# The node stage of layer 0 fused into the table stage of layer 1, and queries of blocks 8 to 24 made in the edge stage

**Profile.** One profiled execution on the slowest core, in us unless ns is written; L12 is line 12 of the kernel. 1 busy time (PEld: TensorE's weight loads), 2 busy tenths in 40 slices (PEclk: granted clock), 3 DMA queues, 4 the chain that ended last, 5 costly groups with the idle time before them and its releaser, 6 DMA issues. The chain is left out here.

```text
span 4620.6 us, 126359 instructions
## 1 busy us (share of the span) xinstructions
PE 3745.0 (81%) x28362; PEld 3392.2 (73%) x28362; DVE 3492.0 (76%) x12314; ACT 3171.3 (69%) x7476; POOL 3116.6 (67%) x3276
## 2 busy tenths in 40 slices
PE   8878788888878878878797887888788778878887
PEld 7667777777777777777686777777777777777777
DVE  6467777777777778877864877777777777777787
ACT  3367777777777777777334777777777777777774
POOL 0277777777777777777203777777777777777773
PEclk9899999989999999999898999999999999898998
DMA  8766666666666666666267676666666666666662
GB/s 277 256 189 195 197 195 196 191 197 197 192 197 199 198 195 193 194 196 198 61 240 240 188 199 195 194 193 197 196 193 192 197 193 191 197 191 191 197 198 64
DMA packets 742449, 896.01 MB, mean 194 GB/s; under 512 B 120563, under 2 KB 597809, under 8 KB 741554
## 3 DMA queue, kind: packets, MB, share of 16 engines
q1 hardware_dynamic: 585009, 463.76, 32.6%
q0 software_dynamic: 154752, 422.78, 32.5%
q10 hardware_dynamic: 1792, 0.10, 0.0%
HBM read 794.81 MB, written 91.36 MB: 192 GB/s over the span
## 5 line engine op out<-in xcount | busy, mean ns | idle before, releaser
L805 POOL DMA_INDIRECT edge_kv<-kv_table,edge_ix x3224 | 3065.3, 951 | 1186.3 <-issue 916.4
L935 PE MATMUL bank<-edge_onehot,edge_msg 128*128 128x128 f32 x6464 | 944.0, 299 | 196.0 <-DVE edge_msg L1010 195.1
L1019 DVE TENSOR_TENSOR acc<-acc,bank 128x128 f32 x3232 | 918.1, 284 | 208.1 <-PE bank L940 64.9
L823 ACT ACTIVATE edge_dist<-ramp,edge_ix 128x128 bf16<-128x128 f32 x3232 | 1020.9, 388 | 0.0
L935 PEld LDWEIGHTS bank<-edge_onehot,edge_msg 128*128 128x128 f32 x6464 | 845.7, 208 | 225.0 <-issue 106.2
L904 PE MATMUL bank<-edge_spread,edge_qw 128*128 128x128 f32 x6464 | 916.5, 287 | 24.9 <-DMA edge_qw<-queries 23.4
L849 ACT ACTIVATE edge_qe<-bank 128x512 f32<-128x512 f32 x808 | 475.5, 589 | 649.0 <-PE bank L904 636.8
L922 PE MATMUL bank<-edge_prod,head_sum 128*128 128x128 f32 x6464 | 913.1, 292 | 0.3
L904 PEld LDWEIGHTS bank<-edge_spread,edge_qw 128*128 128x128 f32 x6464 | 829.1, 201 | 43.5 <-ACT edge_spread L837 24.1
L922 PEld LDWEIGHTS bank<-edge_prod,head_sum 128*128 128x128 f32 x6464 | 818.0, 202 | 18.2 <-DVE edge_prod L1003 0.7
L914 PE MATMUL bank<-ident,edge_kv 128*128 128x128 f32 x3232 | 524.8, 287 | 257.0 <-DMA edge_kv<-kv_table,edge_ix 255.5
(11 more groups left out here) (144 smaller groups left out, 3417.5 us busy)
## 6 DMA issues: line engine op xcount, KB each, us to landing
edge_qw<-queries SPq DMA_DIRECT2D x3232, 64.0 KB
edge_pl<-places SPq DMA_DIRECT2D x202, 512.0 KB
kv_table<-tab_rows SPq DMA_DIRECT2D x100, 768.0 KB, 3.9
edge_kv<-kv_table,edge_ix POOLq DMA_INDIRECT x3224
edge_em<-edge_masks SPq DMA_DIRECT2D x202, 192.5 KB
queries<-tab_q_rows SPq DMA_DIRECT2D x50, 128.0 KB, 3.4
edge_tm<-tile_masks SPq DMA_DIRECT2D x202, 4.0 KB
acc<-in_x SPq DMA_DIRECT2D x6, 512.0 KB, 5.8
```

The source lines that it names most:

```text
L805: pool.indirect_dma_start(kv[ch.tri][:, j, :], None, table[:, :], bass.IndirectOffsetOnAxis(ap=ix[ch.tri][:, j:j + 1], axis=0)).then_inc(s ...
L823: last = a.activation(dist[q % 2][:, k, :], ramp[:, :], ACT.Abs, bias=rel[:, j:j + 1], scale=-1.0)
L935: last = t_.matmul(ag_ps[q % 2][:, k * TE:(k + 1) * TE], msg[:, q * QT + k, :], onehot[ch.par][:, q * QT + k, :], start=True, stop=True)
L1019: v.tensor_tensor(acc[:, bass.ds(at[j], TE)], acc[:, bass.ds(at[j], TE)], ag_ps[q % 2][:, k * TE:(k + 1) * TE], ALU.add).then_inc(s["added ...
```

**Starting point.**

| what | value |
|---|---|
| time, median of 3 | 4627.58 us (4622.19 to 4630.4) |
| profiled execution | 4622.32 us, span 4620.6 us, mean granted clock 0.928 |
| PE / DVE / ACT / POOL busy, share of the span | 81% / 76% / 69% / 67% |
| first projection of layer 0, and its first gather | 14.3 us, 206.2 us |
| first product (L1003) and first messages (L1010) of layer 0 | 214.6 us, 262.2 us |
| node stage of layer 0, first mask to last renewal | 2272.2 to 2306.6 us |
| last projection of layer 1, and its first gather | 2473.9 us, 2484.4 us |
| first product and first messages of layer 1 | 2492.9 us, 2540.2 us |

**Reference program.**

```python
N, D, H, HD = (6250, 128, 8, 16)          # nodes, features, heads, features of a head
NT, ET, L = (3, 6, 2)                     # node types, edge types, layers
def typed_linear(x, tids, W):
    out = jnp.zeros((x.shape[0], W.shape[-1]), x.dtype)
    for t in range(W.shape[0]):
        out = out + jnp.where((tids == t)[:, None], x @ W[t], 0.0)
    return out

def hgt_layer(x, ntype, src, dst, etype, Wk, Wq, Wv, Wa, pri, Watt, Wmsg, skip):
    k = typed_linear(x, ntype, Wk).reshape(n, H, HD)
    q = typed_linear(x, ntype, Wq).reshape(n, H, HD)
    v = typed_linear(x, ntype, Wv).reshape(n, H, HD)
    k_e, q_e, v_e = (k[src], q[dst], v[src])
    ...                                    # kw = k_e @ Watt[etype], mv = v_e @ Wmsg[etype], by head
    a = jnp.sum(kw * q_e, axis=-1) * pri.T[etype] / SQRT_D
    ...                                    # attn = softmax of a over the edges of each dst
    h = jax.ops.segment_sum(mv * attn, dst, num_segments=n)
    h = typed_linear(h, ntype, Wa)
    alpha = jax.nn.sigmoid(skip)[ntype][:, None]
    return h * alpha + x * (1.0 - alpha)
...
out = _layernorm(x + layers(x), axis=-1)
```

**Modification.**

- `node_out` is gone. In the table stage of layer 1, `mask_h`, `mix` and `renew` do its work block by block, three blocks ahead of the projections, the first three while the weights are loaded. `acc` is cleared block by block.
- The table stage makes queries for blocks 0 to 7 only. Those of blocks 8 to 24, and the scaling of the features of these blocks by 1 - alpha, stand at the head of the edge stage (`late_mask`, `late_scale`, `late_query`, `late_out`), ahead of the first product on VectorE and of the first spreading on TensorE. Their scratch is the third buffer of gathered rows, so the gathers of chunk 2 wait for them, and so do the query loads of chunk 1.
- From block 8 the keys and values of block b + 1 are projected between the transforms of block b, with `kv_ps` and `kv_t` doubled.

Cut to its core:

```diff
--- before.py
+++ after.py
...
-            if l < L - 1:
-                node_out(nc, l, out_sems, banks, x_t, acc, ntype_b, w_h)
-            else:
+                  head_rep, head_exp, head_sum, lane, table, queries, places, edge_masks, tile_masks, x_t, ntype_b, rest, Wq)
+            if l == L - 1:
                 node_rows(nc, out_sems, banks, x_t, acc, ntype_b, ident, w_h, x, out)
 
 
...
-        kv_t = sb("kv_t", [P, 2, NB])
+        kv_t = [sb(f"kv_t{i}", [P, 2, NB]) for i in range(2)]
...
+        w_next = sb("w_next", [P, NT, D]) if l > 0 else w_h
+        masked_h = [sb(f"masked_h{i}", [P, NT, NB]) for i in range(2)] if l > 0 else None
+        kv_ps, q_ps, tab_ps, mix_ps = banks[0:2], banks[1], banks[2:6], banks[6:8]
...
@@ -535,7 +539,11 @@
                     prep.pool_first(pool)
                     prep.pool_rest(pool)
                     pool.wait_ge(prep.turned, TURN_AT["x", NT_GROUPS - 1] + 1)
-                pool.memset(acc[:, :], 0.0).then_inc(s["acc_zero"], 1)
+                    pool.memset(acc[:, :], 0.0).then_inc(s["acc_zero"], 1)
+                else:
+                    for b in range(NBLK):
+                        pool.wait_ge(s["cols_masked"], (b + 1) * NT)
+                        pool.memset(acc[:, b * NB:(b + 1) * NB], 0.0).then_inc(s["acc_zero"], 1)
...
+                def mask_h(b):
+                    if b >= 2:
+                        dve.wait_ge(s["mixed"], b - 1)
+                    for t in range(NT):
+                        v.scalar_tensor_tensor(masked_h[b % 2][:, t, :], ntype_b[:, b * NB:(b + 1) * NB], float(t), acc[:, b * NB:(b + 1) * NB],
+                                               ALU.is_equal, ALU.mult).then_inc(s["cols_masked"], 1)
+
+                def renew(b):
+                    dve.wait_ge(s["mixed"], b + 1)
+                    v.tensor_tensor(x_t[:, b * NB:(b + 1) * NB], x_t[:, b * NB:(b + 1) * NB], mix_ps[b % 2][:, 0:NB], ALU.add).then_inc(s["x_new"], 1)
...
-                mask(0)
+                if l > 0:
+                    mask_h(0)
+                    mask_h(1)
+                    for b in range(3):
+                        renew(b)
+                        mask_h(b + 2)
+                        if b == 1:
+                            mask(0)
+                else:
...
                 for b in range(NBLK):
                     evac(b, 0)
-                    evac(b, 1)
-                    if prep and b in CASTS:
-                        prep.cast(dve, CASTS[b])
-                    scale(b)
-                    if b + 2 < NBLK:
+                    if b < QB:
+                        if l > 0:
+                            renew(b + 3)
+                            mask_h(b + 5)
+                        evac(b, 1)
+                        if prep and b in CASTS:
+                            prep.cast(dve, CASTS[b])
+                        scale(b)
                         mask(b + 2)
-                    if b >= 4:
+                        if b >= 4:
+                            next(more, None)
+                    else:
+                        if prep and b in CASTS:
+                            prep.cast(dve, CASTS[b])
+                        if b + 2 < NBLK:
+                            mask(b + 2)
+                        if l > 0 and b + 3 < NBLK:
+                            renew(b + 3)
+                        evac(b, 1)
+                        if l > 0 and b + 5 < NBLK:
+                            mask_h(b + 5)
                         next(more, None)
+                if l > 0:
+                    dve.wait_ge(s["mixed"], NBLK)
+                    gate_weights()
...
-                def project(b):
-
-                    pe.wait_ge(s["masked"], (blocks(b) + 1) * NT)
-                    if blocks(b) > 0:
-                        pe.wait_ge(s["kv_sb"], blocks(b))
-                    for i, w in enumerate((wk, wv)):
-                        for t in range(NT):
-                            last = t_.matmul(kv_ps[:, i * NB:(i + 1) * NB], w[:, t, :], masked[b % 2][:, t, :], start=(t == 0), stop=(t == NT - 1))
-                    last.then_inc(s["tables_kv"], 1)
+                if l == 0:
+                    pe.wait_ge(s["w_in"], 16 * loads * (l + 1))
+
+                def mix(b):
+                    if b >= 2:
+                        pe.wait_ge(s["x_new"], b - 1)
+                    for t in range(NT):
+                        pe.wait_ge(s["cols_masked"], b * NT + t + 1)
+                        last = t_.matmul(mix_ps[b % 2][:, 0:NB], w_h[:, t, :], masked_h[b % 2][:, t, :], start=(t == 0), stop=(t == NT - 1))
+                    last.then_inc(s["mixed"], 1)
+
+                def project(b, kv):
+
+                    if kv == 0:
+                        pe.wait_ge(s["masked"], (blocks(b) + 1) * NT)
+                        before = blocks(b) - (1 if b > QB else 0)
+                        if before > 0:
+                            pe.wait_ge(s["kv_sb"], before)
+                    at = b % 2 if b >= QB else 0
+                    if kv == 0 and b == QB + 1:
+                        pe.wait_ge(s["q_sb"], (l + 1) * QB)
+                    for t in range(NT):
+                        last = t_.matmul(kv_ps[at][:, kv * NB:(kv + 1) * NB], (wk, wv)[kv][:, t, :], masked[b % 2][:, t, :], start=(t == 0), stop=(t == NT - 1))
+                    if kv == 1:
+                        last.then_inc(s["tables_kv"], 1)
...
+                    pe.wait_ge(s["w_in"], 16 * loads * (l + 1))
+                for b in range(QB):
+                    project(b, 0)
+                    project(b, 1)
                     if prep:
                         prep.turn(pe, b)
+                    if l > 0:
+                        mix(b + 3)
                     query(b, 0)
                     transform(b, 0)
                     query(b, 1)
+                    transform(b, 1)
+                project(QB, 0)
+                project(QB, 1)
+                for b in range(QB, NBLK):
+                    if prep:
+                        prep.turn(pe, b)
+                    if l > 0 and b + 3 < NBLK:
+                        mix(b + 3)
+                    if b + 1 < NBLK:
+                        project(b + 1, 0)
+                    transform(b, 0)
+                    if b + 1 < NBLK:
+                        project(b + 1, 1)
                     transform(b, 1)
 
             @block.scalar
...
+                    act.wait_ge(s["kvq_done"], l * QB + b + 1)
+                    wait(act, s["query_out"], (l * QB + b) * 16)
                     a.activation(q_rows[:, :, :], q_ps[:, 0:2 * D].rearrange("p (i f) -> p i f", i=2), ACT.Copy).then_inc(s["q_sb"], 1)
+                    evac(b, 1)
+                projected(QB)
+                for b in range(QB, NBLK):
+                    if prep:
+                        prep.put_back(act, b)
+                    evac(b, 0)
+                    if b + 1 < NBLK:
+                        projected(b + 1)
                     evac(b, 1)
 
...
+        spare = kv[2][:, :, :].rearrange("p j f -> p (j f)")
+        late_wq = spare[:, 0:NT * D].rearrange("p (t n) -> p t n", t=NT)
+        late_rows = [spare[:, (3 + 2 * i) * D:(5 + 2 * i) * D].rearrange("p (i f) -> p i f", i=2) for i in range(2)]
+        late_masked = [spare[:, 7 * D + i * NT * NB:7 * D + (i + 1) * NT * NB].rearrange("p (t n) -> p t n", t=NT) for i in range(4)]
+        late = list(range(QB, NBLK))
+
+        def late_before(b):
+            return l * len(late) + (b - QB)
+
         def scores_t(ch):
             return chunk_ps[ch.par][:, 0:P]
...
                     p, was = ch.par, ch.before(2)
+                    if not ch.before(1):
+                        sp.dma_start(late_wq, Wq[l].rearrange("t k n -> k t n")).then_inc(s["late_wq"], 16)
+                    elif not ch.before(2):
+                        for i in range(2):
+                            sp.wait_ge(s["late_out"][i], 16 * ((late_before(NBLK) + 1 - (i + QB) % 2) // 2))
...
+                    if isinstance(ch.turn, int) and ch.c == 2:
+                        pool.wait_ge(s["late_scaled"], late_before(NBLK) * NT)
+                        for i in range(2):
+                            pool.wait_ge(s["late_out"][i], 16 * ((late_before(NBLK) + 1 - (i + QB) % 2) // 2))
                     pool.nop(nofuse=True)
...
+
+                def late_out(b):
+                    n = late_before(b)
+                    act.wait_ge(s["late_mm"], n + 1)
+                    i = n % 2
+                    wait(act, s["late_out"][i], 16 * (n // 2))
+                    a.activation(late_rows[i], ag_ps[i][:, 0:2 * D].rearrange("p (i f) -> p i f", i=2), ACT.Copy).then_inc(s["late_sb"], 1)
+                    act.wait_ge(s["late_sb"], n + 1)
+                    act.dma_start(queries[b * NB:(b + 1) * NB, :].rearrange("(i p) f -> p i f", p=P), late_rows[i]).then_inc(s["late_out"][i], 16)
 
...
+                        for b in late:
+                            late_out(b)
```

(109 more changed lines are left out.)

32 lines of the change are left out of this document (16 added, 16 removed).

**After the run.** Run time went down by 0.73%.

The kernel with the change took 4589.66 us (median of 4, 4586.85 to 4593.21) and the one before 4625.96 us: a ratio of 0.9927, 95% interval 0.9914 to 0.9939, or some 34 us less (the two medians are 36.3 us apart). 4601 us were predicted, with a range of 4580 to 4622.

The account below looks back on a forecast made before the run. TensorE was taken to bound the table stages and GpSimd's gathers the edge stages. The terms, -32 (layer 1), -21 (layer 0) and +26 (edge starts), summed to -27 us: 4601 us, range 4580 to 4622.

Parts of the forecast that it names:

- What bounds the kernel: Table stages: TensorE, busy 20.00 of 20 us and 29.90 of 30; edge stages: 3,224 gathers, 951 ns each.
- Layer 1, from the node stage to the first gather: Layer 1's node and table stages: fusion 4.5 us less a start cost, queries of 17 blocks 30 us; 32 us less together.
- Layer 0, 21 us less predicted: Layer 0's table stage: the same 30 us of queries leave, but stores then need over 300 GB/s; 21 us less.
- The start of the edge stages: Head of each edge stage: late VectorE work delays first messages, GpSimd stalls 13 us for chunk 3's buffer; 26 in all.
- The way to a slower kernel: Edge stages: late queries at half clock hold each by 32 us, layer 0 gains nothing; about 4660 us, chance 0.09.

Follow-up runs that it names:

- the fusion alone: Against the kernel before: node products moved into layer 1's table loop, all 25 blocks' queries kept in the table stage, no projections ahead; ratio 0.9973, median 4609.96 us.

**Why the prediction was right, and which steps of it missed.**

The main cause of the measured 34 us: from block 8 on, the query products left the table stages, where TensorE sets the pace, and the projections of the next block took their place between the two halves of the transforms. With the node products moved into the loop and nothing else changed, a block of layer 1 took 7.66 us (6.45 before, without them) and the kernel 12 us less than before; with the queries gone and the projections in their place a block takes 6.00 us and the kernel 34 us less. With the queries gone but the two transforms side by side, a block took 6.99 us, and only 7 us of the 34 were left, or 11 where the projections were still made a block ahead.

The second cause is the fusion. In layer 1 the first transforms now come 12.6 us behind the first mask of the node products, where it was 47.9, and that frees more than the products take in the loop. The two need each other: with the queries moved and the projections ahead, but the node stage left to itself, the kernel took only 8 us less than before, and layer 1's blocks waited more for the table's stores (32.3 us in total on ScalarE and VectorE, from 2300 to 2465 us, against 15.9 us with the whole change).

- **What bounds the kernel: right.** TensorE was the limit of the table stages and GpSimd's stream of gathers that of the edge stages. The stream ran at some 20 us a chunk in every kernel once the start was over, and the gains of the table stages reached the end of the kernel but for what the starts took back.
- **Layer 1, from the node stage to the first gather, 32 us less predicted: measured 34.1.** The sum was right, its two terms were not. The reasoning had the node products stay on TensorE and the queries of 17 blocks leave it, and that holds. For the fusion it counted 34 us removed against 29.5 us added to the loop, less a start cost, some 2 us in all; the fusion alone took 9.3 us off this part, as the first transforms came 34.6 us sooner and the loop grew by 25.3 (21 blocks by 1.21 us each). For the queries it counted 30 us; from the fusion alone to the whole change the part fell by 24.8. The two misses cancel, which is luck. And the prediction counted each query as TensorE time that simply goes away. The queries also were the work between the two halves of the transforms, while ScalarE and VectorE emptied the four PSUM banks that both halves write. Without a substitute, 1.0 of the 1.7 us a block came back as a wait and a stretched transform (0.56 us, and 1.49 against 0.93 us). The prediction did not name the projections ahead at all; with them put directly ahead of their own transforms again the kernel took 27 us more. That the sum was near is owed also to this part of the change, which the prediction took for granted.
- **Layer 0, 21 us less predicted: 13.7 measured. The term was mis-sized.** It was 30 us for the queries, less what the table's stores to DRAM would take back, and this reason was right in kind. With the node stage left apart layer 0 started its gathers at 192.9 us, against 192.5, so this is a matter of layer 0 alone. Waits for the table's stores from 20 to 206 us, before, and in the second fence after (us in total, times, longest):

```profile
ACT tab_rows L676 <- DMA kv_table<-tab_rows: 12.3, 5, 4.9
DVE tab_rows L575 <- DMA kv_table<-tab_rows: 12.2, 5, 5.1
```
```profile
ACT tab_rows L764 <- DMA kv_table<-tab_rows: 32.8, 15, 7.5
DVE tab_rows L599 <- DMA kv_table<-tab_rows: 29.9, 13, 7.4
```

  The longest, 7.5 us, ends at 153.9 us; the same queue had issued the stores of the edge masks at 140.57 us, and the DMA engines moved 341 GB/s from 140 to 160 us. TensorE was busy for 14.22 of these 20 us. That the masks' stores cause this wait was not tried by itself. A second cost the prediction left out: TensorE stood twice behind such waits, and its granted clock was then 0.54 (115 to 120 us) and 0.50 (155 to 160), the lower of its two levels, 1.2 GHz. The same transforms took 2.19 us instead of 0.93 and a projection 2.77 instead of 1.46:

```profile
113.37 2.19 PE L715 MATMUL bank<-tab_bd,tab_kv_t 32*128 32x192 f32 x16 [3.67 <-ACT tab_rows L764]
...
116.82 2.77 PE L690 MATMUL bank<-tab_masked,tab_wk 128*128 128x256 f32 x6
...
154.47 2.19 PE L715 MATMUL bank<-tab_bd,tab_kv_t 32*128 32x192 f32 x16 [5.78 <-ACT tab_rows L764]
```

  Before, this happened once after the first blocks, at 161.5 us. One stretch more is worth at most some 3 us by these rows (an estimate).
- **The start of the edge stages, 13 us each predicted: 8.4 and 9.4 measured at chunk 7, where the start is over, and 7.4 and 6.0 over the whole streams. Mis-sized, and its mechanism missed.** The prediction had the late masks and scales on VectorE delay the first product and the first messages, and GpSimd stand still for the buffer that these messages free for chunk 3. The first product was predicted 34 us late; it was 30.1 and 30.3 us late. From there to the first messages the prediction let half be given back. It was more: 24.8 us instead of 47.3 in layer 1. So the messages came 63.6 us behind the first gather (55.8 before), in time for a chunk 3 that was itself 9.0 us late. What had made it late was, first, ScalarE's order: the copy of chunk 2's gather indices stands behind the late queries and the first chunk's work, and GpSimd waited 4.7 and 6.0 us for it. With that copy made early the wait was gone and chunk 3 came 4 us sooner; only then did the first messages hold it in layer 1, for 1.3 us instead of 13. Second, the gathers of chunks 0 and 1 took longer themselves (below), 3.9 us in layer 0.
- **The way to a slower kernel: did not come.** It had the late queries run at half clock, 60 us for each edge stage, and no gain in layer 0. In the four windows of 10 us from layer 1's first gather (2443.78 us) TensorE's granted clock was 0.64, 1.00, 1.00 and 1.00, and VectorE was busy 9.6 to 9.7 of each 10 us while TensorE was busy at most 8.0. So VectorE was the limit, as the sum had it.

**What to carry to other kernels.**

When work is taken out of a saturated engine's loop, ask what else that work did: here it also covered the time in which other engines emptied the banks, and 23 to 27 of 34 us hung on other work being put in just that place. Two halves that share buffers want independent work between them, not ahead of both. A part that gives little by itself can be worth more with another: 12 and 8 us alone were 34 together. A stage laid over the start of another is priced by the first thing that is released late, and that can be a small copy that merely stands behind it in its engine's order.

**What the runs showed of the hardware.**

The gathers took longer to issue while VectorE was busy with the late masks and scales. For the 16 of chunk 0 the mean rose from 0.96 to 1.10 us in layer 0 and from 0.95 to 1.08 in layer 1; by chunk 2 it was 0.96 and 0.95. That made chunk 1 start 22.4 and 22.1 us behind the first gather instead of 20.2 and 20.0. With the late work gone (the fusion alone) it was 20.3 and 20.0 again. Three gathers of layer 1 with the VectorE work that ran when they began, and one under the first product of the edge stage:

```profile
2447.25 1.09 DVE L1148 SCALAR_TENSOR_TENSOR edge_kv<-ntype_b,x_t 128x256 f32<-128x256 bf16 x3
2447.94 1.22 POOL L923 DMA_INDIRECT edge_kv<-kv_table,edge_ix  x1 [0.31 <-issue]
...
2448.64 1.00 DVE L1158 SCALAR_TENSOR_TENSOR x_t<-edge_kv,rest,x_t 128x256 f32<-128x256 f32 x2
2449.47 1.00 POOL L923 DMA_INDIRECT edge_kv<-kv_table,edge_ix  x1 [0.30 <-issue]
...
2450.57 0.35 DVE L1155 TENSOR_SCALAR x_t<-edge_kv,rest 128x256 f32<-128x256 f32 x1
2450.77 0.96 POOL L923 DMA_INDIRECT edge_kv<-kv_table,edge_ix  x1 [0.30 <-issue]
...
2482.56 1.28 DVE L1171 TENSOR_TENSOR edge_prod<-bank,edge_qe 128x512 f32<-128x512 f32 x2
2483.25 0.95 POOL L923 DMA_INDIRECT edge_kv<-kv_table,edge_ix  x1 [0.30 <-issue]
```

The masks end at 2448.34 us and the gather beside them at 2449.16, 0.82 us later. The next two gathers end 0.83 and 0.81 us behind the scales beside them. So it is throughout: of the 57 gathers issued under the late masks and scales, 51 ended 0.82 us after the mask or scale that ran when they began, whether they took 0.96 or 1.23 us for it. The very first, of layer 0, took 1.40 us. The other five took 0.94 to 0.95 us; they began just ahead of a scale, or together with a mask. The gather under the product was not held, although that ran for 0.59 us more, and none of the 980 gathers that began under a VectorE instruction with one operand in PSUM took more than 0.96 us. So the wait is for single VectorE instructions, not for the busy engine as such.

The Trainium skill, "GPSIMD Engine Reference", section "Specifications", says that GpSimd shares its SBUF interfaces with VectorE and contends with VectorE's instructions that have two inputs in SBUF or run in a two-port mode. The masks and two of a block's three scales read two tensors from SBUF, the edge stage's product one tensor from SBUF and one from PSUM, and the trace agrees with that: 1.22 and 1.00 us beside the former, 0.95 beside the latter. The third scale (L1155) reads one tensor, and the gathers beside it were held in the same way (0.96 us); whether it runs in a two-port mode no run here shows.
